# Gate and positions in PSUM, another order of the last turns, and the last expert's split behind the slot table

**Profiler page.** The page is one execution under the profiler, slowest core; times in us unless marked ns, Lnnn a source line. Parts: engine busy times, 40 slices in busy tenths (PEclk is TensorE's granted clock), DMA queues, the critical chain, the costliest instruction groups (busy, mean ns, idle before and its releaser), DMA issues.

```text
span 252.9 us, 4730 instructions
## 1 busy us (share of the span) xinstructions
PE 201.6 (80%) x1298; PEld 184.2 (73%) x1298; DVE 170.2 (67%) x570; ACT 115.5 (46%) x235; POOL 105.1 (42%) x124
## 2 busy tenths in 40 slices
PE   0495799989669998898665019999999999999970
PEld 0494789888569887798554007999999999999960
DVE  4676778664565888868866723687777876877641
ACT  2466455343568878775742001433434334334320
POOL 3144422620385689878888600113133131331231
PEclk9999599999959999989755555999999999999997
DMA  6991632349006147436620122232210000000000
GB/s 182 390 299 41 199 115 69 103 124 379 3 0 216 23 194 247 139 137 221 188 93 15 64 56 57 67 98 80 73 47 18 16 22 6 31 28 8 29 14 0
DMA packets 15734, 25.86 MB, mean 102 GB/s; under 512 B 3767, under 2 KB 12659, under 8 KB 14688
## 3 DMA queue, kind: packets, MB, share of 16 engines
q1 hardware_dynamic: 13840, 22.40, 27.4%
q0 software_dynamic: 1872, 3.18, 3.7%
HBM read 19.50 MB, written 6.76 MB: 104 GB/s over the span
## 4 chain that ended last, share of the span: by engine, by line
PE 53%; DMA 11%; DVE 11%; issue 9%; ACT 7%; POOL 5%; POOLq 1%; SPq 0%; DVEq 0%; ACTq 0%
PE bank L1261 7%; DMA stage<-in_w_all 5%; PE bank L993 4%; PE bank L1237 4%; PE bank L997 4%; PE bank L996 4%; PE bank L994 4%; PE bank L995 4%; PE bank L1262 3%; PE bank L1252 2%; DMA near_rows<-gram 2%; PE bank L988 2%; ACT wall L506 2%; ACT wall L508 1%; DVE gst L656 1%
## 5 line engine op out<-in xcount | busy, mean ns | idle before, releaser
L455 POOL DMA_INDIRECT out_rows<-yo,rows x23 | 22.4, 972 | 81.8 <-DVE yo L960 69.1
L1261 PE MATMUL bank<-wall,HH 128*128 x92 | 29.4, 375 | 1.5 <-DVE HL L940 1.5
L945 DVE TENSOR_TENSOR gh<-gh,bank 128x470 f32<-128x470 f32 x23 | 14.8, 645 | 21.9 <-PE bank L997 21.1
L611 ACT ACTIVATE HH<-bank 128x512 fp32r<-128x512 f32 x23 | 13.8, 598 | 27.7 <-PE bank L1237 27.7
L617 ACT ACTIVATE FH<-bank 128x256 fp32r<-128x256 f32 x23 | 8.8, 384 | 31.7 <-PE bank L1252 30.3
L1262 PE MATMUL bank<-wall,HL 128*128 x92 | 23.2, 252 | 0.0
L409 POOL DMA_INDIRECT token_rows<-rows,posi x16 | 18.0, 1127 | 7.8 <-issue 7.8
L427 POOL TENSOR_TENSOR wall<-stage,wall 128x940 fp32r<-128x940 f32 x8 | 18.6, 2324 | 6.4 <-ACT wall L508 3.2
L993 PE MATMUL bank<-wall,FH 128*128 x46 | 19.8, 430 | 1.0 <-DVE FL L948 1.0
L614 ACT ACTIVATE gh<-bank 128x470 f32<-128x470 f32 x23 | 13.0, 564 | 13.4 <-PE bank L997 13.4
L1261 PEld LDWEIGHTS bank<-wall,HH 128*128 128x128 f32 x92 | 17.3, 188 | 1.8 <-issue 1.7
(11 more groups left out here) (225 smaller groups left out, 662.7 us busy)
## 6 DMA issues: line engine op xcount, KB each, us to landing
stage<-in_w_all SPq DMA_DIRECT2D x8, 1324.0 KB
rows<-token_rows SPq DMA_DIRECT2D x23, 98.0 KB
near_rows<-gram SPq DMA_DIRECT2D x8, 243.0 KB, 2.7
xcm<-in_x_cm SPq DMA_DIRECT2D x2, 768.0 KB, 8.0
rows<-in_x_tm SPq DMA_DIRECT2D x1, 1536.0 KB, 13.2
token_rows<-emptyt SPq DMA_DIRECT2D x1, 882.0 KB, 5.3
taps_sb<-near_rows SPq DMA_DIRECT2D x8, 103.0 KB, 2.1
small_sb<-in_small SPq DMA_DIRECT2D x1, 704.0 KB, 7.9
```

Of the source, the lines that this page charges most:

```text
L455: pool.indirect_dma_start(out=out, out_offset=bass.IndirectOffsetOnAxis(ap=rows[:, j, C + 2:C + 3].bitcast(U32), axis=0), in_=yo[:, par], ...
L1261: nc.tensor.matmul(dst[:, 0:2 * C], HH[:, 1 - par, k], w(0, P, c0, c0 + 2 * C), start=(k == 0), stop=False)
```

**Old kernel.**

| | us |
|---|---|
| time, median of 3 (lowest to highest) | 255.94 (254.17 to 258.37) |
| the profiled execution's own time | 254.83 |
| its span | 252.9 |
| mean granted TensorE clock, share of full | 0.892 |
| PE / DVE / ACT / POOL busy | 201.6 / 170.2 / 115.5 / 105.1 |

**Reference program.**

```python
x = x + _L0_conv_ref(_gn(x), L0_conv_conv_w, L0_conv_conv_b)
t = _to_tokens(x)                     # 8 x 256 tokens x 192
t = t + _L1_attn_ref(_ln_t(t), wq, wk, wv)      # causal, one head
t = t + _L1_ffn_ref(_ln_t(t), Wg, bg, W1, W2, W3)
```

```python
gate = xf @ Wg.T + bg
vals, idx = jax.lax.top_k(gate, 1)
h = silu(xf @ W1[e].T) * (xf @ W2[e].T)         # 192 -> 469, e = idx
out = h @ W3[e].T
```

**Change tried.**

- The gate's logits and the positions (`lg`, `pos`) move from SBUF into unused columns of PSUM bank 7.
- VectorE does `leftover` ahead of the gate instead of at the turn's end for experts 0 to 5; those of experts 6 and 7 come behind the slot table.
- In turns 8 to 10 VectorE does the gate of image t-3 ahead of the statistics of image t-2; TensorE and ScalarE have another order there too. The last image's logits go to bank 3, so their matmuls no longer wait for the positions of the image before.
- In all other turns TensorE turns image and rows ahead of the counts.
- GpSimd leaves out the last expert's low parts; VectorE does them (`low_weights`) behind the table. GpSimd's root writes straight into the token rows, without its copy.
- The waits for split weights move into each slot: slot j waits for the first j+1 experts. An expert without tokens gets one slot.

```diff
@@ -90,6 +90,7 @@
 
 
 AHEAD = 2
+SPLIT_LAST = EXPERTS - 2
 
 S1 = {}
 S2 = {}
...
@@ -140,6 +141,8 @@
             return s2[:, S2[name][0]:S2[name][1]]
 
         ident = c2("id")
+        lg = bank[7][:, P:P + 2 * EXPERTS].rearrange("p (h e) -> p h e", e=EXPERTS)
+        pos = bank[7][:, P + 2 * EXPERTS:P + 2 * EXPERTS + HALVES]
 
         unread = rows[:, TILES:SLOTS].rearrange("p j c -> p (j c)")
         sc_sb, Pr, PT = (unread[:, 3 * P * k:3 * P * (k + 1)] for k in range(3))
...
@@ -413,11 +413,11 @@
             def token_root(b):
 
                 pool.wait_ge(var_ready, b + 1 + AHEAD)
-                nc.gpsimd.tensor_scalar(lnv[:], ln2[:, :, 1], EPS, None, ALU.add).then_inc(ln_ready, 1)
+                y = rows[:, HALVES * b:HALVES * (b + 1), C + 1]
+                pool.wait_ge(t2_ready, b + AHEAD)
+                nc.gpsimd.tensor_scalar(lnv[:], y, EPS, None, ALU.add).then_inc(ln_ready, 1)
                 pool.wait_ge(ln_ready, b + 1)
-                nc.gpsimd.tensor_tensor(ln2[:, :, 1], lnv[:], half_c[:, 0:HALVES], ALU.pow).then_inc(rs_ready, 1)
-                pool.wait_ge(rs_ready, b + 1 + AHEAD)
-                nc.gpsimd.tensor_copy(rows[:, HALVES * b:HALVES * (b + 1), C:C + 2], ln2[:]).then_inc(t2_ready, 1)
+                nc.gpsimd.tensor_tensor(y, lnv[:], half_c[:, 0:HALVES], ALU.pow).then_inc(t2_ready, 1)
 
             def weights_lo(e):
 
...
@@ -431,17 +431,17 @@
                                         w3[:, :, 0].bitcast(F32), ALU.subtract).then_inc(wall_lo, 1)
 
 
-            for s in (rs_ready, t2_ready):
-                pool.sem_inc(s, AHEAD)
+            pool.sem_inc(t2_ready, AHEAD)
             for t in range(1, IMAGES + 3):
                 if t >= 3:
                     pool.wait_ge(pos_ready, t - 2 + AHEAD)
-                if t <= EXPERTS:
+                if t < EXPERTS:
                     weights_lo(t - 1)
-                if t <= IMAGES:
                     token_root(t - 1)
                 if t >= 3:
                     scatter_tokens(t - 3)
+                if t == IMAGES:
+                    token_root(t - 1)
             pool.sem_inc(yo_free, AHEAD)
 
             def send_slot(j, par):
...
@@ -525,15 +525,19 @@
                 sc.wait_ge(v_ready, t + 1 + AHEAD)
                 nc.scalar.activation(V[:, par].rearrange("p h c -> p (h c)"), bank[2][:, 0:HALVES * C], ACT.Copy).then_inc(v_copied, 1)
 
+            def take_rows(b):
+
+                sc.wait_ge(t2t_ready, b + 1 + AHEAD)
+                nc.scalar.activation(x2T[:].rearrange("p t x -> p (t x)"), bank[6][:], ACT.Copy).then_inc(x2_copied, 1)
+
             def step(t, par):
                 if t == 2:
                     sc.wait_ge(ln1_ready, 3)
                 if on(t, 0):
                     take_xt(t, par)
-                if on(t, 3):
-                    sc.wait_ge(t2t_ready, t - 2 + AHEAD)
-                    nc.scalar.activation(x2T[:].rearrange("p t x -> p (t x)"), bank[6][:], ACT.Copy).then_inc(x2_copied, 1)
-                if 0 <= t - 2 < EXPERTS:
+                if on(t, 3) and t <= IMAGES:
+                    take_rows(t - 3)
+                if 0 <= t - 2 < EXPERTS - 1:
                     weights_hi(2, t - 2)
                 if on(t, 1):
 
...
@@ -543,6 +547,8 @@
                                          accum_out=ssum[:, 1:2]).then_inc(exp_ready, 1)
                 if on(t, 0):
                     take_u(t, par)
+                if t == IMAGES:
+                    take_rows(IMAGES - 2)
                 if on(t, 1):
                     sc.wait_ge(pt_ready, t + AHEAD)
                     nc.scalar.activation(PT[:], bank[4][:, 0:3 * P], ACT.Copy).then_inc(pt_copied, 1)
...
@@ -553,6 +559,9 @@
                 if 0 <= t - 1 < EXPERTS:
                     weights_hi(0, t - 1)
                     weights_hi(1, t - 1)
+                if t == IMAGES:
+                    take_rows(IMAGES - 1)
+                    weights_hi(2, EXPERTS - 1)
 
             def norm_image(t):
 
...
@@ -750,11 +759,40 @@
                 nc.vector.tensor_tensor(uAl[:, par], bank[1][:, 0:PIX], UH[:, par, 0].bitcast(F32), ALU.subtract)
                 nc.vector.tensor_tensor(uBl[0:CB, par], bank[1][0:CB, PIX:2 * PIX], UH[0:CB, par, 1].bitcast(F32), ALU.subtract).then_inc(ul_ready, 1)
 
+            def low_weights(e):
+
+                ve.wait_ge(wall_hi, e + 1)
+                ve.wait_ge(wall_hi3, e + 1)
+                ve.wait_ge(wall_lo, e)
+                w, raw = wall[:, e], stage[:, e % 2]
+                w3 = w[:, 3 * W12:WALL].rearrange("p (k s c) -> p k s c", s=2, c=C)
+                nc.vector.tensor_tensor(w[:, W12:2 * W12], raw[:, 0:W12], w[:, 0:W12].bitcast(F32), ALU.subtract)
+                nc.vector.tensor_tensor(w3[:, :, 1], raw[:, 2 * W12:STAGE].rearrange("p (k c) -> p k c", c=C),
+                                        w3[:, :, 0].bitcast(F32), ALU.subtract).then_inc(wall_lo, 1)
+
             def leftover(e):
 
                 ve.wait_ge(wall_hi, e + 1)
                 w = wall[CB:P, e, 2 * W12:3 * W12]
                 nc.vector.tensor_tensor(w, stage[CB:P, e % 2, W12:2 * W12], w.bitcast(F32), ALU.subtract).then_inc(wall_q, 1)
+
+            def gate(t, link):
+
+                ve.wait_ge(g_ready, t - 2 + AHEAD)
+                ve.wait_ge(t2_ready, t - 2 + AHEAD)
+                logits = bank[3] if t == IMAGES + 2 else bank[7]
+                wide = [P, HALVES, EXPERTS]
+                desc = c2("desc").rearrange("p (h e) -> p h e", h=2)
+                for h in range(HALVES):
+                    ins = nc.vector.scalar_tensor_tensor(out=lg[:, h], in0=logits[:, EXPERTS * h:EXPERTS * (h + 1)],
+                                                         scalar=rows[:, 2 * t + (h - 6), C + 1:C + 2],
+                                                         in1=c2("bg")[:, EXPERTS * h:EXPERTS * (h + 1)], op0=ALU.mult, op1=ALU.add)
+                link(ins)
+                link(nc.vector.tensor_reduce(gmx[:], lg, AX_X, ALU.max))
+                link(nc.vector.tensor_tensor(lg, lg, gmx[:].rearrange("p (h a) -> p h a", a=1).to_broadcast(wide), ALU.is_ge))
+                link(nc.vector.tensor_tensor(lg, lg, desc, ALU.mult))
+                link(nc.vector.tensor_reduce(gmx[:], lg, AX_X, ALU.max))
+                nc.vector.tensor_tensor(oh[:], lg, gmx[:].rearrange("p (h a) -> p h a", a=1).to_broadcast(wide), ALU.is_equal).then_inc(oh_ready, 1)
 
             def step(t, par):
                 done = [0]
...
@@ -786,45 +824,33 @@
                         ins = nc.vector.scalar_tensor_tensor(out=row, in0=bank[5][:, C * h:C * (h + 1)], scalar=rsum[:, h:h + 1], in1=row,
                                                              op0=ALU.mult, op1=ALU.add)
                     ins.then_inc(o_taken, 1)
+                if on(t, 3) and t >= IMAGES:
+                    gate(t, link)
+                if on(t, 2):
                     ve.wait_ge(o_taken, t - 1 + AHEAD)
                     hold()
                     for h in range(HALVES):
                         ins = nc.vector.bn_stats(tstat[:, h], rows[:, bass.ds(2 * t + (h - 4), 1), 0:C].rearrange("p a c -> p (a c)"))
                     link(ins)
-                    ve.wait_ge(t2_ready, t - 2 + AHEAD)
-                    hold()
                     for h in range(HALVES):
-                        ins = nc.vector.bn_aggr(ln2[:, h], tstat[:, h])
+                        ins = nc.vector.bn_aggr(rows[:, 2 * t + (h - 4), C:C + 2], tstat[:, h])
                     ins.then_inc(var_ready, 1)
                 if on(t, 0):
                     low_u(t, par)
-                if on(t, 3):
-
-                    ve.wait_ge(g_ready, t - 2 + AHEAD)
-                    ve.wait_ge(t2_ready, t - 2 + AHEAD)
-                    desc = c2("desc").rearrange("p (h e) -> p h e", h=2)
-                    for h in range(HALVES):
-                        ins = nc.vector.scalar_tensor_tensor(out=lg[:, h], in0=bank[7][:, EXPERTS * h:EXPERTS * (h + 1)],
-                                                             scalar=rows[:, 2 * t + (h - 6), C + 1:C + 2],
-                                                             in1=c2("bg")[:, EXPERTS * h:EXPERTS * (h + 1)], op0=ALU.mult, op1=ALU.add)
-                    link(ins)
-                    link(nc.vector.tensor_reduce(gmx[:], lg[:], AX_X, ALU.max))
-                    link(nc.vector.tensor_tensor(lg[:], lg[:], gmx[:].rearrange("p (h a) -> p h a", a=1).to_broadcast(wide), ALU.is_ge))
-                    link(nc.vector.tensor_tensor(lg[:], lg[:], desc, ALU.mult))
-                    link(nc.vector.tensor_reduce(gmx[:], lg[:], AX_X, ALU.max))
-                    nc.vector.tensor_tensor(oh[:], lg[:], gmx[:].rearrange("p (h a) -> p h a", a=1).to_broadcast(wide), ALU.is_equal).then_inc(oh_ready, 1)
+                if 0 <= t - 2 < SPLIT_LAST:
+                    leftover(t - 2)
+                if on(t, 3) and t <= IMAGES - 1:
+                    gate(t, link)
                 if on(t, 3):
```

(70 more changed lines are left out.)

**Predicted.** The expert stage was taken as bound by TensorE, its work unchanged, so only its start moves. Overlapping terms gave about 6 us along VectorE, 5.5 along GpSimd; the time falls 6 to 7 us to 249.2 us, range 246.0 to 252.8.

**Effect.** Faster: a run takes 2.4% less time than it did.

| | before | after |
|---|---|---|
| time, median of 10 runs, us | 256.73 | 250.04 |
| lowest to highest, us | 254.17 to 258.37 | 248.04 to 252.30 |
| ratio to before, 95% interval | | 0.9755 (0.9704 to 0.9805) |
| profiled execution: time / span, us | 254.83 / 252.9 | 249.68 / 247.8 |
| mean granted TensorE clock | 0.892 | 0.908 |

What follows compares the result with a forecast made beforehand.

Steps and rivals of the forecast that it cites:

- The sum: Up to the experts' start: last positions near 136 us, first slot near 143.5 us, so the time falls by 6 to 7 us.
- The terms with a size: Before the last positions: GpSimd's low parts 2.20 and 1.76 us; VectorE's leftover 1.14, comparison 1.20 to 0.2, matmul wait about 2.
- GpSimd's scatters filling it: On GpSimd's path to the last positions: its remaining scatters fill it, so about 5.5 us are won there.
- The terms at the last gate: Between the last two gates a leftover of 1.14 us goes; the last gate's matmuls no longer wait about 2 us for positions.
- PSUM for the slow comparison, 1 us: On VectorE, a comparison taking 1.20 us in SBUF during GpSimd's subtraction would take an estimated 0.2 us in PSUM.
- The earlier leftover: On VectorE in the turns: doing the leftover earlier brings each load of weights forward by a microsecond or so.
- The change leaves its work alone: In the expert stage, from 149.64 us to the end: work unchanged, so the gain is what its start moves forward.
- the 0.3 us that was to stick out: Behind the slot table on VectorE: 3.2 us of added work fits the idle stretch before the first slot, except perhaps 0.3 us.
- The strongest counter-case: ScalarE still waits for the last weights' DMA, GpSimd's scatters queue behind: 3 us won, 253 us; within 2% had chance 0.26.

**Why the prediction was right, and where a term was off.**

**Main cause.** The experts' stage starts when the last token rows are scattered. In the kernel before two paths ended there side by side: GpSimd was busy until 142.03 us, and the positions that the last scatter needs were written at 141.94 us. The change shortened both, and neither half does it alone. From GpSimd's path it took two subtractions of 2.20 and 1.76 us (the last expert's low parts). With only these put back on GpSimd the kernel took 253.95 us instead of 250.04: this move is the largest single part that was tried, 3.9 us of a gain of 6.3 to 6.7. Made alone in the kernel before, the same move gave only 1.8 us (254.69 us), because the other path stayed: the rows of image 6 stood on ScalarE behind weights whose DMA landed at 129.06 us, and were copied at 130.92 us. In the changed kernel they are copied ahead of the weights, at 123.90 us. Everything but the move of the low parts gave 2.5 us, and both parts together gave 2 us more than their sum. (By the ratios to before, 1.6 us each, and 3 us more than the sum.)

**Where the time was won.** The times between the positions of one image and the next, in the traces, us:

| kernel | image 4 to 5 | 5 to 6 | 6 to 7 | last positions at | first slot at | time, median |
|---|---|---|---|---|---|---|
| before | 8.51 | 8.02 | 4.86 | 141.94 | 149.64 | 256.73 |
| changed | 4.77 | 4.40 | 4.94 | 135.41 | 143.05 | 250.04 |
| changed, low parts back on GpSimd | 4.78 | 6.18 | 7.39 | 138.79 | 146.58 | 253.95 |
| changed, turns 8 to 10 in the old order | 6.68 | 5.33 | 4.86 | 138.38 | 145.96 | 251.56 |
| changed, gate and positions in SBUF | 7.01 | 5.41 | 3.95 | 136.38 | 143.94 | 249.88 |
| changed, leftovers and counts as before | 5.96 | 6.28 | 4.05 | 136.79 | 144.43 | 250.86 |

The gain came in the two turns before the last. TensorE's clock is not its cause in the first of them: from image 4 to 5 the changed kernel had a granted clock of 1.00, and the one with the low parts back on GpSimd 0.72, with the same 4.8 us. Of the rest, none of the three parts in the table (the leftovers and the counts are one part) cost more than 1.5 us between the medians when it was taken back, and how the gain divides among them is open.

**The sum.** It forecast the last positions near 136 us and the first slot near 143.5; the trace has 135.41 and 143.05, from 141.94 and 149.64 before. The time was forecast at 249.2 us and is 250.04, inside the range; faster by over 2% holds for the ratio, though its interval reaches 1.95%. The steps do not carry so close a hit. The terms with a size add up to 4.1 us along VectorE (1.14, 1.0 and 2) and 3.96 us along GpSimd; what brought them to 6 and 5.5 us had none. And a first slot 6.1 us earlier, from 255.94 us, gives 249.8 us, not 249.2. That the total fits is in part luck.

**Which engine sets the end.** The prediction let both VectorE (6 us) and GpSimd (5.5 us) set it, with GpSimd's scatters filling it. That both paths counted was right. After the change the trace shows GpSimd: the last gate waited 2.13 us for its root, behind four scatters that start 1.27 to 1.38 us apart.

**The terms at the last gate.** The prediction took away a leftover of 1.14 us between the last two gates, and a wait of 2 us of the last gate's matmuls for the positions before. Between these two points nothing was won: from the positions of image 6 to the last gate it took 2.26 us before (the leftover, and a wait of 0.86 us) and 2.29 us after, of which 2.13 us were the wait for GpSimd's root. With the old order of turns 8 to 10 the last gate waited 2.03 us for its logits, so the size of that wait was right, and that kernel took 251.56 us, 1.5 us more, for the whole order.

**PSUM for the slow comparison, 1 us.** The comparison of 1.20 us was in the gate of image 6, beside a subtraction; after the change GpSimd does no subtraction there, so its 0.18 us proves nothing for PSUM. The gate of image 5 does: beside a subtraction the comparison took 0.98 us before, 0.18 us in PSUM, and 2.44 us with only the tiles put back in SBUF. In that trace the first slot came 0.9 us later, near the forecast 1 us, but the time of 249.88 us shows no loss, and four runs cannot resolve it.

**The earlier leftover.** The prediction gave each load of weights a microsecond or so. The last load's high parts began 4.1 us earlier (129.15 to 125.04 us). With the leftovers back at the end of their turns and TensorE's order of before, they began at 128.38 us and the kernel took 250.86 us, 0.8 us more, which is not resolved; the same two moves made alone in the kernel before gave 256.73 us, no gain.

**The step that missed.** "The change leaves its work alone" was said of the expert stage, so that all that the start wins would reach the end. In the two traces the start moved by 6.6 us, the span only from 252.9 to 247.8. One part, 0.75 us, is the change's: it puts the leftover of expert 7 into the first slots, where it makes VectorE's low parts of the first slot late, and from the second product to the third it took 4.67 instead of 3.92 us; with that leftover put into an earlier idle stretch it took 4.05. From the third product to the last both kernels run at the same 3.9 us, 5.67 us apart. Another part, 0.6 us, stands at the end of this trace, in the stores of the last rows (the chain, after):

```profile
235.77 3.59 DMA out_rows<-yo,rows
...
240.31 2.13 DMA out_rows<-yo,rows
```

The last stores could start only when the one before had landed; in the trace of the kernel before they followed VectorE's last addition. This does not belong to the change: with the whole expert stage as before, in the kernel that has only the leftovers and counts moved, such a store is on the chain too (the chain of that kernel),

```profile
246.76 3.73 DMA out_rows<-yo,rows
```

and with the low parts put back on GpSimd, and the slots as changed, it is not. So it does not follow the change. The 3.1 us of added work behind the table fitted with 0.55 us to spare, so the 0.3 us that was to stick out did not.

**The strongest counter-case.** It was that ScalarE would still wait for the last weights' DMA before it copies the last image's rows, and only 3 us would be won. ScalarE did copy them behind the last weights, at 128.31 us, but it had waited only 0.16 us for the weights and then 1.41 us for TensorE, and the last gate began at 132.76 us, when GpSimd released it. The case did not come about, because the high parts of the weights began 4 us earlier and GpSimd was later than ScalarE.

**What to carry to other kernels.**

Where a pipeline empties, ask of each engine what it still does that the next stage's start does not need at once, and put it behind that start, into a stretch in which an engine is idle anyway. Waits that run side by side hide each other: one part made alone gave 1.8 us, all the rest without it 2.5, both over 6, so a part that does little alone is not yet a part to drop. A wait that another engine ends is no sure reserve either: a stall of 2.3 us on VectorE passed through GpSimd to the start of the next stage, although the last gate had 2.13 us of waiting. And an order is changed in pairs: with VectorE's leftovers back at the end of their turns, while TensorE kept the order made for the other place, the kernel lost 4.6 us or more, though the pair as a whole is worth 1 us or so at most between the medians.

**What the runs showed of the hardware.**

A VectorE operation of 16 elements per partition, both inputs in SBUF, can take as long as GpSimd's work beside it: 2.44 us (122.39 to 124.83), across the end of one subtraction on GpSimd (120.83 to 123.04) and the whole of the next (122.97 to 124.79). With the operand in PSUM it took 0.18 us (at 123.67 us, beside a subtraction that ran from 123.69 us). The other way round, GpSimd's subtraction took 3.12 instead of 2.2 us when a leftover of 1.14 us started 0.05 us ahead of it. The Trainium skill, "SBUF — State Buffer", section "Who interferes with whom", says that a VectorE instruction with two SBUF inputs contends with a GpSimd instruction that reads SBUF, and its section "SBUF: two separate sides" that this is an exclusive lock, which the other fully waits for; both traces agree, and in the first the comparison did not get in between the two subtractions.

TensorE can stand for half a microsecond between slots when the low parts come late. Before the change the matmuls that use a slot's low parts ran straight into the next slot's transposes, 2.03 us after the low parts were done (159.26 to 161.29 us). After it the low parts of the first slot were done at 153.51 us, the last matmul ended at 155.06, and the transposes began at 155.60 us, although the product that they read was ready at 154.38: TensorE stood for 0.54 us with no wait that the profile shows. The same gap is 0.52 to 0.54 us in three other kernels with the leftover in that place. With the leftover moved away there was no gap (154.37 to 156.46 us). Why was not tried.

A TensorE that is busy without a gap can be at the lower of its two clock levels (1.2 instead of 2.4 GHz). In the kernel with only the leftovers put back the granted clock was 0.52 from 113.4 to 117.4 us and 1.00 from 117.4 to 119.0 us, with TensorE busy all the time. At the lower level its 192-column matmuls started 0.21 us apart, at the upper one 0.11 us.
